# Two PSUM banks in turn for the key/value rows and for the queries of an attention unit

### What does this kernel compute?

```python
kv = concatenate([context, layernorm(x)], axis=1)
q = rms_norm(latents @ Wq, q_norm_w)          # 32 heads of 128
k = rms_norm(kv @ Wk, k_norm_w)               # 8 heads of 128
v = kv @ Wv
scores = einsum('bhgqd,bhkd->bhgqk', q, k) / sqrt(128)
out = einsum('bhgqk,bhkd->bhgqd', softmax(scores), v)
x = x + out @ Wo
x = x + bitlinear(silu(bitlinear(n, w_gate)) * bitlinear(n, w_up), w_down)   # n = layernorm(x)
```

### What does the change do?

The spare half of `b_up` and the bank `b_pt`, which the attention used only for small sums of scales, become second banks: even units write K and V to `b_up[:, 1]` and queries to `b_pt`, odd units to `b_kv` and `b_q`. `kv_rows(n)` and `queries(n)` wait for the readers of unit n-2 instead of n-1. The sums of the scales all go to `b_up[:, 0]`. Waits are added where a shared small buffer is written again, and one ahead of the first transposition of the feed-forward block. Every reader of `b_kv` or `b_q` in the attention takes the bank of its unit.

```diff
-        b_fsum = b_up[:, 1, 0:3]
+        b_kvs, b_qs = (b_up[:, 1, :], b_kv), (b_pt, b_q)
+        b_fsum = b_up[:, 0, TILES + 4:TILES + 7]
         b_cstat = b_up[:, 0, 0:TILES]
-        b_wstat = b_pt[:, 0:4]
+        b_wstat = b_up[:, 0, TILES:TILES + 4]
...
             def k_power(n):
...
+                need(pool, kn_done, 2 * n)
                 pool.tensor_tensor(k_r[:, :], k_v[:, :], half[:, 0:2], ALU.pow).then_inc(k_r_done, 1)
             def q_power(n):
...
+                need(pool, qn_done, n)
                 pool.tensor_tensor(q_r[:, :], q_v[:, :], half[:, :], ALU.pow).then_inc(q_r_done, 1)
...
             def squares_k_high_v(n):
                 act.wait_ge(kv_mm, n + 1)
+                need(act, k_sum_done, n)
...
             def squares_q(n):
                 act.wait_ge(q_mm, n + 1)
+                need(act, q_sum_done, n)
...
             def kv_rows(n):
-                need(pe, v_lo_done, n)
+                need(pe, v_lo_done, n - 1)
...
-                        i = parts(b_kv[:, 2 * b * HD:2 * (b + 1) * HD],
+                        i = parts(b_kvs[n % 2][:, 2 * b * HD:2 * (b + 1) * HD],
...
             def queries(n):
-                need(pe, qn_done, n)
+                need(pe, qn_done, n - 1)
...
-                    i = parts(b_q[:, :], lat_cols(False, k, t), lat_cols(True, k, t),
+                    i = parts(b_qs[n % 2][:, :], lat_cols(False, k, t), lat_cols(True, k, t),
...
             pe.wait_ge(id_bf_done, 1)
+            pe.wait_ge(qn_done, UNITS - 1)
             transpose_x(0, 0)
```

More of the change, by code:

```diff
@@ L620, in squares_k_high_v @@
                 act.wait_ge(kv_mm, n + 1)
+                need(act, k_sum_done, n)
                 t = n % TILES
                 for b in range(2):
-                    i = act.activation(sq_junk[:, b, :], b_kv[:, 2 * b * HD:(2 * b + 1) * HD], ACT.Square,
+                    i = act.activation(sq_junk[:, b, :], b_kvs[n % 2][:, 2 * b * HD:(2 * b + 1) * HD], ACT.Square,
                                        scale=1.0 / LIFT, accum_out=k_ss[:, b:b + 1])
@@ L629, in squares_k_high_v @@
                 for b in range(2):
-                    i = act.activation(v_hi[:, n % 4, b, :], b_kv[:, (2 * b + 1) * HD:(2 * b + 2) * HD], ACT.Copy,
+                    i = act.activation(v_hi[:, n % 4, b, :], b_kvs[n % 2][:, (2 * b + 1) * HD:(2 * b + 2) * HD], ACT.Copy,
                                        scale=v_s[:, t, b:b + 1])
@@ L647, in squares_q @@
                 act.wait_ge(q_mm, n + 1)
+                need(act, q_sum_done, n)
                 for h in range(HPG):
-                    i = act.activation(sq_junk[:, 2 + h, :], b_q[:, h * HD:(h + 1) * HD], ACT.Square,
+                    i = act.activation(sq_junk[:, 2 + h, :], b_qs[n % 2][:, h * HD:(h + 1) * HD], ACT.Square,
                                        scale=1.0 / LIFT, accum_out=q_ss[:, h:h + 1])
@@ L941, in norm_q @@
                 need(dve, qs_lo_done, n)
-                dve.tensor_tensor(qn[:, :, :], b_q[:, :].rearrange("p (h d) -> p h d", h=HPG),
+                dve.tensor_tensor(qn[:, :, :], b_qs[n % 2][:, :].rearrange("p (h d) -> p h d", h=HPG),
                                   q_r[:, :].rearrange("p (h o) -> p h o", o=1).to_broadcast([P, HPG, HD]),
@@ L959, in norm_k @@
                 for b in range(2):
-                    dve.scalar_tensor_tensor(out=kn[:, b, :], in0=b_kv[:, 2 * b * HD:(2 * b + 1) * HD],
+                    dve.scalar_tensor_tensor(out=kn[:, b, :], in0=b_kvs[n % 2][:, 2 * b * HD:(2 * b + 1) * HD],
                                              scalar=k_r[:, b:b + 1], in1=wrow[:, :],
@@ L970, in low_v @@
                 for b in range(2):
-                    i = dve.scalar_tensor_tensor(out=v_lo[:, n % 4, b, :], in0=b_kv[:, (2 * b + 1) * HD:(2 * b + 2) * HD],
+                    i = dve.scalar_tensor_tensor(out=v_lo[:, n % 4, b, :], in0=b_kvs[n % 2][:, (2 * b + 1) * HD:(2 * b + 2) * HD],
                                                  scalar=v_s[:, t, b:b + 1], in1=v_hi[:, n % 4, b, :],
```

### Where does the old version spend its time?

The page is one execution under the profiler, slowest core; times in us unless marked ns, Lnnn a source line. Parts: engine busy times, 40 slices in busy tenths (PEclk is TensorE's granted clock), DMA queues, the critical chain, the costliest instruction groups (busy, mean ns, idle before and its releaser), DMA issues.

```text
span 707.5 us, 15157 instructions
## 1 busy us (share of the span) xinstructions
PE 675.9 (96%) x4843; PEld 439.2 (62%) x4843; DVE 587.1 (83%) x1352; ACT 498.0 (70%) x1868; POOL 398.1 (56%) x528
## 2 busy tenths in 40 slices
PE   7787899999999999999999999999999999989996
PEld 6464566666666666666666566666666666546663
DVE  5788898688868887798789987998799877778984
ACT  5686578677876788577766786678667645576883
POOL 1667666566665765576556666566666656630100
PEclk9999999999999999999999999999999999999998
DMA  8598379856975688567755886488754543430101
GB/s 270 132 207 153 74 161 173 143 107 156 186 140 111 141 196 155 108 139 156 155 116 115 181 166 121 103 180 175 136 104 106 96 83 67 76 61 1 44 31 45
DMA packets 200286, 89.73 MB, mean 127 GB/s; under 512 B 182672, under 2 KB 182800, under 8 KB 200208
## 3 DMA queue, kind: packets, MB, share of 16 engines
q1 hardware_dynamic: 200208, 88.78, 60.4%
HBM read 42.60 MB, written 2.10 MB: 63 GB/s over the span
## 4 chain that ended last, share of the span: by engine, by line
PE 62%; DVE 21%; POOL 6%; issue 5%; ACT 3%; DMA 2%; SPq 0%; DVEq 0%; POOLq 0%; ACTq 0%
PE b_o L1349 6%; PE b_o L1351 6%; PE b_o L1350 6%; PE b_q L1349 5%; PE b_q L1351 5%; PE b_q L1350 5%; PE b_kv L1349 5%; PE b_kv L1350 5%; PE b_kv L1351 5%; DVE ws L835 4%; PE b_o L1528 2%; DVE qn L942 2%; PE b_up L1495 2%; DVE prob L985 2%; DVE acc L996 2%
## 5 line engine op out<-in xcount | busy, mean ns | idle before, releaser
L642 ACT ACTIVATE prob<-b_s,s_neg,wstat 128x128 f32<-128x128 f32 x256 | 113.8, 454 | 88.7 <-DVE s_neg L953 88.6
L1349 PE MATMUL b_kv<-ws,kvt 128*128 128x256 f16 x512 | 141.2, 276 | 0.7 <-DMA kvt<-xs 0.7
L1350 PE MATMUL b_kv<-ws,kvt 128*128 128x256 f16 x512 | 141.1, 276 | 0.0
L1351 PE MATMUL b_kv<-ws,kvt 128*128 128x256 f16 x512 | 141.0, 275 | 0.0
L529 POOL TENSOR_TENSOR qs<-qn,qs 128x512 f16<-128x512 f32 x64 | 86.0, 1344 | 66.9 <-DVE qs L947 65.8
L1349 PE MATMUL b_q<-ws,kvt 128*128 128x512 f16 x256 | 97.2, 380 | 10.7 <-DVE qn L942 10.1
L1349 PE MATMUL b_o<-ws,ot 128*128 128x512 f16 x256 | 97.0, 379 | 0.2 <-DVE ot L978 0.2
L1350 PE MATMUL b_o<-ws,ot 128*128 128x512 f16 x256 | 97.0, 379 | 0.0
L1351 PE MATMUL b_o<-ws,ot 128*128 128x512 f16 x256 | 97.0, 379 | 0.0
L1351 PE MATMUL b_q<-ws,kvt 128*128 128x512 f16 x256 | 97.0, 379 | 0.0
L1350 PE MATMUL b_q<-ws,kvt 128*128 128x512 f16 x256 | 97.0, 379 | 0.0
(11 more groups left out here) (173 smaller groups left out, 1764.7 us busy)
## 6 DMA issues: line engine op xcount, KB each, us to landing
f_raw<-w_ffn SPq DMA_DIRECT2D x48, 352.0 KB, 3.5
w_raw<-w_attn SPq DMA_DIRECT2D x32, 336.0 KB, 3.8
w_raw<-w_attn SPq DMA_DIRECT2D x16, 352.0 KB, 3.7
w_raw<-w_attn SPq DMA_DIRECT2D x16, 256.0 KB, 3.2
acc<-x SPq DMA_DIRECT2D x8, 256.0 KB, 3.4
ctx_raw<-ctx_t SPq DMA_DIRECT2D x8, 256.0 KB, 4.3
qt<-qs SPq DMA_TRANSPOSE x128, 2.7
y<-res SPq DMA_DIRECT2D x8, 256.0 KB, 2.0
```

Of the source, the lines that this page charges most:

```text
L642: e = act.activation(prob[:, i, :], b_s[:, i * P:(i + 1) * P], ACT.Exp, bias=s_neg[:, i:i + 1], scale=s_scale, accum_out=p_sum[:, i:i + 1])
L1349: pe.matmul(dst, hi, rhi, start=first, stop=False)
L1350: pe.matmul(dst, hi, rlo, start=False, stop=False)
L1351: return pe.matmul(dst, lo, rhi, start=False, stop=last)
```

### What were the times without the change?

| | |
|---|---|
| median of 3 runs | 707.84 us (707.08 to 709.35) |
| the profiled execution: its own time, its span | 709.31 us, 707.5 us |
| TensorE busy | 675.9 us (96%) |
| VectorE busy | 587.1 us (83%) |
| ScalarE busy | 498.0 us (70%) |
| GpSimd busy | 398.1 us (56%) |
| TensorE busy from 40 to 80 us | 30.63 of 40 us |
| TensorE busy from 80 to 120 us | 38.58 of 40 us |
| TensorE busy from 120 to 300 us | 180.00 of 180 us |
| TensorE busy from 300 to 500 us | 198.82 of 200 us |
| granted TensorE clock, mean of the core | 0.995 |
| chain that ended last | PE 62%, DVE 21%, POOL 6%, issue 5%, ACT 3%, DMA 2% |

### Faster or slower?

New time over old: 0.9933, so faster.

With the change the kernel takes 702.33 us (701.9 to 705.4, 7 runs), against 708.34 us (706.35 to 709.35, 7 runs) before; the three runs shown at the beginning are among these. The ratio is 0.9933 with a 95% interval of 0.9918 to 0.9948, which is 4.7 us less, with 3.7 to 5.8 us as the interval. The medians lie further apart, by 6.0 us, and the means by 4.9 us (708.02 and 703.17): three of the seven runs after the change are longer than the rest, 703.61 to 705.4 us. The profiled execution is the longest of them, 705.4 us, with a span of 703.5 us, 4.0 us under the span before.

What follows compares the result with a forecast made beforehand. TensorE was taken to bound nearly all of the attention, losing mostly query waits for VectorE. About 2 us back from 40 to 80 us and about 2 elsewhere, added waits at nothing: 707.84 less 4 gives 703.8 us, range 701.2 to 707.0.

Steps and rivals of the forecast that it cites:

- the step that the forecast rested on: Queries in the attention: with two banks their wait for VectorE to empty the one bank, 10.1 us, loses its cause.
- The two parts of the sum: Attention waits: about 2 of 5.8 us return from 40 to 80 us, about 2 of the other 4.3 us.
- the 10.1 us would not all come back: Query waits: other engines run late by themselves from 40 to 80 us, so only 4 us return in all.
- a lead of some 2 us: TensorE from 40 to 80 us: of 5.8 us of query waits about 2 return, as one lead then kept.
- What limits this lead: Scores product: TensorE gets ahead only until it needs the transposed queries, 1.7 us before the next wait takes over.
- the short waits between units with slack: Query waits outside 40 to 80 us: of 4.3 us, short and between units with slack, about 2 return.
- no wait for the K and V bank matters: K and V rows: no wait for their bank stands in the profile rows cited; no gain was counted for it.
- the added waits cost nothing: Added waits ask for work that VectorE's and GpSimd's fixed order has already done; put at nothing.
- The feared crowding of GpSimd: GpSimd's 64 low parts, crowded with VectorE's reads, each grow 0.05 us: 3.2 us, 711.0 us; slower had chance 0.06.

### Why was the prediction right?

By the ratio the time fell by 4.7 us (interval 3.7 to 5.8; the medians by 6.0), where 4 us were forecast: 702.33 us measured, 703.8 predicted, 701.2 to 707.0 the range. The main cause is the second query bank: TensorE no longer waits for VectorE to normalise the queries out of the only bank, 10.1 us in 13 stops before and none after. This is the step that the forecast rested on, and it held. With the second query bank alone the kernel took 704.1 us (ratio 0.9942), with the second K and V bank alone 708.2 us (0.9999, no change), and with both 702.33 us (0.9933). The two parts of the sum, some 2 us early and some 2 us late, came out at 1.4 and 2.4 us in the traces; that their errors cancel is luck. What the Trainium skill says in "Perfetto Trace Analysis", Matmuls, that independent groups of matmuls should rotate through the PSUM banks so that emptying one overlaps the next group, this kernel bears out for the queries, where a wait stood in the trace, and not by itself for K and V, where none stood.

- That the 10.1 us would not all come back: right. From 40 to 80 us the queries stopped waiting for 5.8 us, and TensorE's waits for two sums that VectorE prepares grew from 1.6 and 1.0 us to 3.2 and 3.8 us.
- That a lead of some 2 us would be kept from that stretch: right in kind, a little large. Up to unit 8 the change won 1.4 us (1.56 less 0.14 at unit 3). This is known to about half a microsecond: in two kernels that kept the old waits there the same lead moved by 0.05 and by -0.54 us. With the second banks in the first 16 units only, the ratio was 0.9973, or 1.9 us.
- What limits this lead was named wrongly. The prediction let the transposed queries end it, at the scores, 1.7 us ahead. In the trace after, the sums stop TensorE first, and the last stop, 0.72 us up to 90.59 us, is for the transposed probabilities of unit 3. That product is 0.68 us earlier than before, and the queries of unit 7 behind it no longer stop, which is 0.87 us by the starts: together that is the lead of unit 8. GpSimd's and VectorE's steps of units 1 to 7 stand 0.14 to 0.19 us ahead of where they stood before, so their pace hardly depends on TensorE's lead. With the stop at the weight sum taken out of TensorE's way, it was 4.36 us ahead at unit 5 and 0.93 us at unit 8, while those steps stayed 0.11 to 0.13 us ahead. With 5.7 us of GpSimd's work cut from 20 to 90 us, unit 8 came 1.39 us earlier, 0.81 us of which stood at unit 3 already. That the other engines set the pace there is shown; which share each has is not.
- That the short waits between units with slack would return 2 us of 4.3: right in kind, somewhat small, and in part by luck. Of these 4.3 us only 2.7 stood late, from 389 us on; 1.4 were the two waits at 86 and 96 us, inside the early stretch, and 0.25 stood at 30 us. In units 37 to 56 the lead grew by 2.9 us and at the queries of the last unit by 1.1 us; 1.5 us were lost again up to the last unit's scores, which leaves 2.4 us. With the second banks from unit 16 on, the ratio was 0.9961, or 2.8 us. What made up for the smaller list is that it shows a stop too short: from 300 to 600 us it has 1.8 us, and the same units gave 2.9 us back.
- That no wait for the K and V bank matters: right for the kernel before. Once TensorE is ahead, the single K and V bank stops it for 0.3 us in three units, as the kernel with the second query bank alone shows.
- That the added waits cost nothing: right as far as the runs can tell, to about 1 us. The kernel with all of them, two K and V banks and one query bank took 708.2 us, against 708.17 us for the kernel before beside it.
- The feared crowding of GpSimd did not come: its low part of the queries takes 1,344 ns on average in both traces.

### What carries over to other kernels?

A bank that one engine fills and another empties costs the stops that the trace shows for the reader, and a second bank is worth at most these, measured from start to start; look for the next wait in the same in-order stream, since TensorE ran into the sums only one or two products later. Split a list of waits by stage: where the engine behind the wait is late by its own order of work, a buffer buys one lead and no more (1.4 us here), and where it is late only in some units, most of the stop comes back (2.9 us here from units 37 to 56). The second pair of banks without a wait of its own bought next to nothing, so banks go first where the wait stands.

### What did the runs show of the hardware?

A short stop of TensorE costs more than its entry among the waits. At the queries of unit 40 the entry was 0.33 us, and by the starts the stop was 0.49 us; two further ones of 0.16 us (queries of units 37 and 53) have no entry at all. Products of 128 columns start 0.055 us apart and are drawn 0.22 us long, so the first 0.16 us of a stop behind them hide under the last one. The Trainium skill says in "Perfetto Trace Analysis", Tensor Engine Instruction, that a matmul's end is an estimate and not a measurement; this trace agrees in that the drawn ends overlap the next starts, and that the lead grew by 0.50 us where the entry said 0.33. So the starts decide.

The last product of the feed-forward block took 4.22 us in both profiled executions, before and after, but 2.54 us with the second banks in the first 16 units only, with 11 matmuls recorded in each. Windows of 5 us near the end, with the granted clock in the column third from the right, first before, then after, then with the banks in the first 16 units only:

```profile
700.00:705.00 5.00, 4.11 (x11) 1.25 (x9) 0.75 (x1) 0.54 (x2) 0.00 (x0) 0.66 0.16 56
```

```profile
695.00:700.00 5.00, 4.63 (x17) 1.79 (x17) 0.73 (x2) 1.24 (x3) 0.00 (x0) 0.66 0.14 52
```

```profile
697.00:702.00 5.00, 2.93 (x17) 1.25 (x15) 1.23 (x2) 1.00 (x3) 0.00 (x0) 1.00 0.17 59
```

At a mean of 0.66 part of this stretch ran at the lower of the two levels, 1.2 instead of 2.4 GHz, behind stops of 1.1 and 0.5 us for the last quantised rows; the third stands at the full level behind the same stops. The 1.7 us between them are over a third of the gain. Of the eight kernels' traces three have this stretch at the lower level (before, the change, the second query bank alone) and five do not, so it does not go with the change, and it does not enter the difference between the traces before and after. Such differences between executions, and the start that varies by up to 2 us, are probably why the seven runs of the change lie between 701.9 and 705.4 us; this was not tried.
